# An attention and feed-forward block: a reordered first stage, and the last batch's projection in fp16 passes

## What was changed

First stage. (1) The first chunk's projection starts with the first k-half of `xnT` copied, and the high halves of x are copied after both; the product that sums the weight maxima moves from ahead of the projection to behind its first tile. (2) `wg` is cast by GpSimd and `wu` by ScalarE, where it was VectorE and GpSimd. (3) VectorE does `gated(c, 0)` ahead of the four `add_ffn`. (4) GpSimd does `keep_values(c)` after two `low_hid`, where c is not 0. (5) The last chunk's down product does all of its high passes ahead of the low ones.

Second stage. The late tiles are now 21 and 23, and tile 22 is the one in the last pair; the last batch's quotients are split in fp16 halves (`osplit`), the front on GpSimd and the back on VectorE, and each fp32 product becomes three fp16 ones. These passes are spread in ones to threes over slots of the last two pairs. The sums of a pair get a semaphore of their own. Loads and stores are reordered on SyncE. The `wlast` products alternate between the upper and lower rows, and the final additions take two tiles at a time.

```diff
-LATE_AT = {6: 22, 11: 23}
-FRONT_AT = {0: 2, 1: 3, 2: 4, 4: 5, 7: 6, 8: 7, 13: 0, 14: 1}
+LATE_TILES = (PAIRS - LAG - 1, PAIRS - LAG + 1)
+LATE_BANK = 3
+LATE_AT = {(PAIRS - 2, 12): (0, range(0, 2)), (PAIRS - 2, 13): (0, range(2, 4)), (PAIRS - 2, 14): (0, range(4, 6)),
+           (PAIRS - 1, 6): (1, range(0, 1)), (PAIRS - 1, 7): (1, range(1, 3)), (PAIRS - 1, 8): (1, range(3, 4)),
+           (PAIRS - 1, 9): (1, range(4, 6))}
+FRONT_AT = {(PAIRS - 2, 7): range(0, 2), (PAIRS - 2, 8): range(2, 3), (PAIRS - 2, 9): range(3, 5),
+            (PAIRS - 2, 10): range(5, 6), (PAIRS - 2, 11): range(6, 8), (PAIRS - 2, 15): range(8, 10),
+            (PAIRS - 1, 0): range(10, 12), (PAIRS - 1, 1): range(12, 14), (PAIRS - 1, 2): range(14, 15),
+            (PAIRS - 1, 5): range(15, 18), (PAIRS - 1, 11): range(18, 20),
+            (PAIRS - 1, 12): range(20, 22), (PAIRS - 1, 13): range(22, 24)}
+LAST_ORDER = [t for n in range(CT) for t in (n, n + CT)]
+PAIR_ORDER = [0, 2, 1, 3]
...
             def store_o(p, slot):
                 sp.dma_start(sums[slot % 2], osb[slot % 2][DH:DH + 32 * (PER_STEP - 1) + 1:32, :]
-                             ).then_inc(o_stored[slot % 2], 16)
+                             ).then_inc(sums_in[slot % 2], 16)
...
             def slot(p, j, load, rows):
-                if p == PAIRS - 2:
-                    sp.wait_ge(inv_stored[0], 16 * QH * (PAIRS - RING) // 2)
-                    load_last(0, front_in)
...
+                if p == PAIRS - RING:
+                    for k in range(2):
+                        sp.wait_ge(inv_stored[k], 16 * QH * (p // 2))
+                    load_last_o(0, front_in)
+                    load_last_inv(0, front_in)
...
             p = PAIRS - 1
-            sp.wait_ge(divided, CREDIT + p - LAG)
-            load_tile(*tile_of(p - LAG + 1)[0:2], (p - LAG + 1) % 2)
+            sp.wait_ge(divided, CREDIT + LOOP_TILES)
+            load_tile(*tile_of(LOOP_TILES + 1)[0:2], (LOOP_TILES + 1) % 2)
+            store_res(*tile_of(LATE_TILES[0]))
             store_o(p - 1, p - 1)
-            sp.wait_ge(divided, CREDIT + p - LAG + 1)
-            load_tile(*tile_of(p - LAG + 2)[0:2], (p - LAG + 2) % 2)
             store_inv(p - 1, p - 1)
-            store_res(*tile_of(p - LAG))
...
+            load_last_o(1, back_in)
...
+            load_last_inv(1, back_in)
...
@@ TensorE
+                    if c == 0 and t == 1:
+                        sum_maxima()
                     for k in range(KD):
+                        if c + t == 0:
+                            pe.wait_ge(xT_copied, k + 1)
...
+            def last_pass(t, g, rows, i):
+                tok = slice(t % CT * P, (t % CT + 1) * P)
+                pe.matmul(last_out(t), osplit[t // CT][0:rows, g, i // 2, tok], (wo_lo if i == 1 else wo_hi)[0:rows, g, :],
+                          start=(g + i + t % 2 == 0), stop=False)
             def project_back(t):
-                pe.matmul(last_out(t), olast[t // CT][0:BACK_ROWS, 1, t % CT * P:(t % CT + 1) * P], wo[0:BACK_ROWS, 1, :],
-                          start=False, stop=False)
+                for i in range(3):
+                    last_pass(t, 1, BACK_ROWS, i)
...
             for t in range(CT):
-                down_most(last, t)
+                down_high(last, t)
+            for t in range(CT):
+                down_low(last, t)
             for t in range(CT):
                 down_rest(last, t)
...
-            pe.wait_ge(back_divided, CPB)
+            pe.wait_ge(back_split, 2 * CPB)
...
-            for t in range(BT):
+            for t in LAST_ORDER:
...
@@ ScalarE
             for k in range(KD):
                 copy_first_x(k)
+            for k in range(KD):
+                high_first_x(k)
...
                     high_x(c + 1)
+                if c == 0:
+                    whole_up()
...
@@ VectorE
-            dve.tensor_copy(wg[:, :, :], int_g).then_inc(wg_ready, 1)
...
+                gated(c, 0)
                 if c:
                     for t in range(CT):
                         add_ffn(c - 1, t)
-                gated(c, 0)
...
-                dve.wait_ge(o_stored[slot % 2], 16 * (PER_STEP + 1) * pairs_before(p, slot))
+                dve.wait_ge(sums_in[slot % 2], 16 * pairs_before(p, slot))
...
-            divide_last(0, front_in, front_divided)
+            add_late(LATE_TILES[0])
             invert(PAIRS - 2, RING - 2)
-            for n in range(LOOP_TILES, (BATCH - 1) * BT):
-                add_late(n)
-            divide_last(1, back_in, back_divided)
+            add_late(LATE_TILES[1])
+            divide_back()
...
@@ GpSimd
-                keep_values(c)
                 if c == 0:
+                    keep_values(0)
                     low_x(1)
                 for j in range(KH):
                     low_hid(c, j)
+                    if c and j == 1:
+                        keep_values(c)
...
+            n = LAST - LAG
+            divide(n, n % 2)
+            divide_front()
+            add_tile(n, n % 2, n)
+            split_max(PAIRS - 1, RING - 1)
```

More of the change, by code:

```diff
@@ L211, in build @@
         olast = [carve(HG * CHUNK, F32, "p (g n) -> p g n", side, g=HG) for _ in range(2)]
-        ilast = [carve(HG * CHUNK, F32, "p (g n) -> p g n", side, g=HG) for _ in range(2)]
+        ilast_room = [carve(HG * CHUNK, F32, None, side) for _ in range(2)]
+        ilast = [r.rearrange("p (g n) -> p g n", g=HG) for r in ilast_room]
+        osplit = [r.bitcast(FP16).rearrange("p (g s n) -> p g s n", g=HG, s=2) for r in ilast_room]
         rlast = carve(BT * DIM, F32, "p (t d) -> p t d", side, t=BT)
@@ L227, in build @@
         wg_ready = sem("wg_ready")
-        wud_ready = sem("wud_ready")
+        wu_ready = sem("wu_ready")
+        wd_ready = sem("wd_ready")
         stats_done = sem("stats_done")
@@ L286, in build @@
         o_stored = [sem(f"o_stored{i}") for i in range(2)]
+        sums_in = [sem(f"sums_in{i}") for i in range(2)]
         inv_done = sem("inv_done")
@@ L307, in build @@
         back_divided = sem("back_divided")
+        front_split = sem("front_split")
+        back_split = sem("back_split")
         wlast_set = sem("wlast_set")
@@ L348, in with_tile, with tile_in_pair @@
             return p >= LAG
+        def tile_in_pair(p):
+            return p - LAG + (p + 1 == PAIRS)
         def pair_base(p):
@@ L459, in store_res @@
             def store_res(b, t, n, k):
-                if isinstance(n, int) and n >= LOOP_TILES:
-                    sp.wait_ge(late_done, n - LOOP_TILES + 1)
+                if n in LATE_TILES:
+                    sp.wait_ge(late_done, LATE_TILES.index(n) + 1)
                 else:
-                    sp.wait_ge(res_done, n + 1)
+                    sp.wait_ge(res_done, min(n + 1, LOOP_TILES))
                 sp.dma_start(out_t[bass.ds(b, 1), :, bass.ds(t, 1), :].rearrange("o p t d -> p (o t d)"),
@@ L505, in _, with load_last_o @@
                         load_pair(p, p)
-            def load_last(g, landed):
+            def load_last_o(g, landed):
                 rows = P if g == 0 else BACK_ROWS
@@ L512, in load_last, with load_last_inv @@
                     sp.dma_start(olast[k][0:rows, g, :], o_d[BATCH - 1, g, 0:rows, tok]).then_inc(landed, 16)
+            def load_last_inv(g, landed):
+                rows = P if g == 0 else BACK_ROWS
+                for k in range(CPB):
+                    tok = slice(k * CHUNK, (k + 1) * CHUNK)
                     src = inv_groups[BATCH - 1, g, 0:rows // DH, tok]
@@ L554, in _ @@
             slot(p, p, False, True)
+            sp.wait_ge(divided, CREDIT + LOOP_TILES - 1)
+            load_tile(*tile_of(LOOP_TILES)[0:2], LOOP_TILES % 2)
             p = PAIRS - 1
-            sp.wait_ge(divided, CREDIT + p - LAG)
-            load_tile(*tile_of(p - LAG + 1)[0:2], (p - LAG + 1) % 2)
+            sp.wait_ge(divided, CREDIT + LOOP_TILES)
+            load_tile(*tile_of(LOOP_TILES + 1)[0:2], (LOOP_TILES + 1) % 2)
+            store_res(*tile_of(LATE_TILES[0]))
             store_o(p - 1, p - 1)
-            sp.wait_ge(divided, CREDIT + p - LAG + 1)
-            load_tile(*tile_of(p - LAG + 2)[0:2], (p - LAG + 2) % 2)
             store_inv(p - 1, p - 1)
-            store_res(*tile_of(p - LAG))
+            for k in range(2):
+                sp.wait_ge(o_stored[k], 16 * PER_STEP * (PAIRS // 2 - k))
+            load_last_o(1, back_in)
             for k in range(2):
                 sp.wait_ge(inv_stored[k], 16 * QH * (PAIRS // 2 - k))
-            load_last(1, back_in)
-            for n in range(LOOP_TILES, (BATCH - 1) * BT):
-                store_res(*tile_of(n))
-            for k in range(4):
+            load_last_inv(1, back_in)
+            store_res(*tile_of(tile_in_pair(p)))
+            store_res(*tile_of(LATE_TILES[1]))
+            for n, k in enumerate(PAIR_ORDER):
                 two = slice(2 * k, 2 * k + 2)
-                sp.wait_ge(last_res, 2 * k + 2)
+                sp.wait_ge(last_res, n + 1)
```

(120 more changed lines are left out.)

21 lines of the change are left out of this document (5 added, 16 removed).

## The program it belongs to

```python
x: (4, 1024, 256) f32; 16 heads of 16; hidden 768
xn = layernorm(x)
q = rotary(xn @ Wq) * 16 ** -0.5
kv = rotary(xn @ Wkv)                    # keys and values are the same
attn = softmax(q @ kv.T) @ kv            # for each batch and head
ffn = (silu(xn @ wg.T) * (xn @ wu.T)) @ wd.T   # int weights / 127
return x + attn @ Wout + bout + ffn
```

## The kernel as it stood

| | us |
|---|---|
| median of 3 runs (825.84 to 827.42) | 826.01 |
| time of the profiled execution | 825.99 |
| its span in the profile | 824.1 |
| PE busy | 796.4 (97%) |
| DVE busy | 743.5 (90%) |
| ACT busy | 691.3 (84%) |
| POOL busy | 272.5 (33%) |

### One profiled run, no edit

How to read it: one execution, slowest core, us unless ns; L and a number is a source line. 1 busy time by engine, 2 the same in 40 slices (tenths; PEclk the granted TensorE clock), 3 DMA queues, 4 the chain that set the end, 5 groups by cost and what they waited for, 6 DMA issues and landing times.

```text
span 824.1 us, 19134 instructions
## 1 busy us (share of the span) xinstructions
PE 796.4 (97%) x7316; PEld 295.5 (36%) x7316; DVE 743.5 (90%) x893; ACT 691.3 (84%) x1270; POOL 272.5 (33%) x502
## 2 busy tenths in 40 slices
PE   4998999998999999999999999999999999999997
PEld 2354555554323333333333333333333333333234
DVE  5898888887999999999999999999999999999702
ACT  5665555545999999999999999999999999999982
POOL 3797888885020100001222222222222222222210
PEclk9999999999999999999999999999999999999999
DMA  9666554445011111112112222122222122222322
GB/s 311 146 151 149 128 117 109 108 104 122 23 30 36 31 31 30 32 39 52 50 49 54 56 57 50 50 53 53 55 58 54 49 51 53 59 53 51 87 70 74
DMA packets 111680, 60.55 MB, mean 73 GB/s; under 512 B 71372, under 2 KB 101900, under 8 KB 111588
## 3 DMA queue, kind: packets, MB, share of 16 engines
q1 hardware_dynamic: 111588, 59.32, 28.5%
HBM read 28.57 MB, written 16.90 MB: 55 GB/s over the span
## 4 chain that ended last, share of the span: by engine, by line
PE 85%; POOL 4%; ACT 3%; DVE 3%; issue 3%; DMA 1%; SPq 0%; DVEq 0%; ACTq 0%; POOLq 0%
PE ps L756 33%; PE ps L773 18%; PE ps L738 15%; PE ps L633 7%; PE ps L647 3%; ACT arena L1018 2%; POOL arena L1348 1%; DVE negmax L1180 1%; DMA arena<-w_up_dram 1%; PE ps L610 1%; PE ps L612 1%; PE ps L611 1%; PE ps L682 1%; PE ps L784 1%; POOL side L1339 1%
## 5 line engine op out<-in xcount | busy, mean ns | idle before, releaser
L1180 DVE TENSOR_REDUCE negmax<-ps 128x2 f32<-128x1024 f32 x512 | 588.9, 1215 | 6.2 <-PE ps L773 5.8
L1018 ACT ACTIVATE arena<-ps 128x512 f32<-128x512 f32 x1024 | 555.3, 595 | 31.8 <-PE ps L738 10.0
L756 PE MATMUL ps<-arena 128*32 128x256 f32 x4072 | 326.5, 392 | 2.4 <-issue 2.2
L738 PE MATMUL ps<-qs,ks 51*128 51x512 f16 x1024 | 197.8, 382 | 3.3 <-ACT arena L1018 2.1
L773 PE MATMUL ps<-ks,qs 48*128 48x512 f16 x972 | 189.4, 386 | 0.1
L756 PEld LDWEIGHTS ps<-arena 128*32 128x32 f32 x4072 | 80.4, 107 | 128.3 <-issue 127.2
L773 PEld LDWEIGHTS ps<-ks,qs 48*128 48x128 f16 x972 | 46.5, 92 | 195.5 <-DVE negmax L1180 143.4
L1453 POOL TENSOR_TENSOR arena<-arena,x_all 128x256 f32<-128x256 f32 x22 | 16.0, 728 | 230.4 <-ACT arena L1039 230.4
L633 PE MATMUL ps<-arena,side 128*128 128x512 f16 x384 | 88.9, 380 | 3.3 <-DVE side L1125 3.3
L738 PEld LDWEIGHTS ps<-qs,ks 51*128 51x128 f16 x1024 | 50.7, 93 | 77.1 <-ACT arena L1018 43.6
L1382 POOL TENSOR_TENSOR mparts<-rowmax,munit 128x16 f16<-128x16 f32 x32 | 7.1, 222 | 210.4 <-DVE rowmax L1190 210.4
(11 more groups left out here) (118 smaller groups left out, 519.2 us busy)
## 6 DMA issues: line engine op xcount, KB each, us to landing
parts_d<-arena SPq DMA_DIRECT2D x64, 128.0 KB
x_all<-x_dram SPq DMA_DIRECT2D x8, 512.0 KB, 8.9
qs<-parts_d SPq DMA_DIRECT2D x64, 64.0 KB, 1.9
ks<-parts_d SPq DMA_DIRECT2D x64, 64.0 KB, 1.9
o_d<-arena SPq DMA_DIRECT2D x124, 32.0 KB
arena<-o_d SPq DMA_DIRECT2D x24, 128.0 KB
arena<-inv_d SPq DMA_DIRECT2D x48, 64.0 KB
out_dram<-arena SPq DMA_DIRECT2D x24, 128.0 KB, 1.8
```

The costliest lines, as they stand in the source:

```text
L738: mm = pe.matmul(ps[:, score_bank(place(p, kt, 2 * half + a)), :], ks[ring][top:top + ROWS, kt * P:(kt + 1) * P], qs[ring][top:top + ROWS, ...
L756: mm = pe.matmul(ps[32 * j:32 * j + 32, 7, cols], vstage[pl % 2][:, j % 2, kt, :], probs[PER_STEP * (kt % PBUF) + j][:, cols], start=(kt = ...
L1018: act.activation(probs[PER_STEP * (kt % PBUF) + j], ps[:, score_bank(place(p, kt, j)), :], ACT.Exp).then_inc(exp_done, 1)
L1180: dve.tensor_reduce(negmax[pl % 2][:, h, :, kt], ps[:, bank:bank + 2, :], AX.X, ALU.max, negate=True).then_inc(max_done, 1)
```

## Forecast, written ahead of the run

In the last pair TensorE's fp32 projection was taken to interrupt ScalarE's exponentials. Gains of 3.5 (last pair), 0.9 and 0.5 (tail) and 1.5 (first stage, net) sum to 6.4 us, giving 819.6 us, between 816.8 and 822.8.

## Measured

The edit hardly moved the run time (-0.23%).

The changed kernel took 824.56 us (median of 20 runs, 822.55 to 826.5) against 826.0 us (20 runs, 825.28 to 827.9): ratio 0.9977, 95% interval 0.9969 to 0.9984. It is faster by 1.4 us by the medians (1.9 by the ratio) where 6.4 were forecast. Its runs spread over 4 us, those of the kernel before over 2.6.

The account below looks back on a forecast made before the run.

Parts of the forecast that it names:

- The gated product ahead of the additions: First stage, VectorE: gated product before the feed-forward additions removes two of TensorE's three waits for VectorE, 2 us gained.
- The sum of the weight maxima behind the first projected tile: First stage, slow start: summing behind a tile delays the rotary tables and the first gated product by about 1 us.
- The 1.3 us wait ahead of the sum: First stage, start: removing this wait is of no use, as the projection isn't what ends last.
- The last chunk's high halves first: First stage, last chunk: about half of TensorE's 1.3 us wait for the high halves should go, 0.6 us gained.
- The last two pairs: Second stage: fp16 passes replace the fp32 projection, much moves a pair earlier; 3.5 of ScalarE's 4.8 idle us gained.
- The tail: Behind the last slot: back projection as fp16 passes gains about 0.9 us, alternating wlast products and fewer additions perhaps 0.5.
- The passes of the back: Behind the last slot: last four tiles 1.92 us in fp32, 1.3 as twelve passes; with two tiles ahead, about 0.9 gained.
- The back's split on VectorE: Last pair: the added splits fill VectorE while it is idle and should just be done in time.
- the split that comes too late: Feared slower way: back's split, about 2 us longer on VectorE behind DMAs, comes after the last slot; time about 827 us.
- the first chunk's delay: Feared slower way, with the late split: first chunk's delay runs through all chunks, the gain is spent waiting; about 827 us.

## Review

### Why the prediction missed: the first stage's sign

The forecast was 819.6 us, with 816.8 as its lower and 822.8 as its upper bound; the kernel took 824.56. The main cause is one step: the forecast said that doing the first gated product ahead of the four feed-forward additions on VectorE would remove two of TensorE's waits and give 2 us. With that one order put back, and all else of the change kept, the kernel took 819.25 us, 5.3 us less. By the traces the new order cost 0.41 us in chunk 2, 0.38 in chunk 3, 0.81 in each of chunks 4 to 6 and 1.26 in chunk 7, 4.5 us in all (chunk lengths of the changed kernel less those with the order put back, one profiled execution each); the rest of the 5.3 us lies within what single runs differ by.

The first stage ended 3.6 us later than in the kernel before, and the traces split this into four parts: 4.5 us for that order, 1.5 for chunks 0 and 1 together (the projection of chunk 2 started at 59.66 against 58.12 us), less 1.26 gained in chunk 7 and 1.15 in chunk 2.

- **The gated product ahead of the additions: +2 us forecast, -4.5 us by the traces.** The forecast read the wait list, where TensorE waited three times for VectorE's gated product, and took it that VectorE got to it too late because of the additions. But what the gated product waits for is ScalarE's silu: in the kernel before the additions ended as the silu did, so they were free. After the change VectorE sat idle 1.18 us for the silu, began the gated product 0.06 us earlier in the chunk, and did the additions (1.4 us) behind it, in time that the row maxima needed; those came 0.93 us later and TensorE waited 0.74 us for them in each of chunks 4 to 6. In the kernel before, the three waits for the gated product were in chunks 0, 1 and 2. Chunk 0 has no additions, and in chunks 1 and 2 the new order shortened the waits only from 0.68 and 1.01 us (with the old order put back) to 0.54 and 0.97, which is 0.2 us where 2 were forecast. Chunks 3 to 6 had no wait of TensorE at all, so the order had nothing to win there and much to lose. The forecast did not look at the waits one by one.
- **The sum of the weight maxima behind the first projected tile: -1 us forecast; by the medians about -1.1.** With the sum ahead of the projection again the kernel took 823.42 us, against 824.56, which fits the forecast, though the intervals overlap and the size isn't settled. The profiled executions differ by 2.75 us, and more goes into that than the late sum: the sum came 3.1 us later than in the kernel before (15.99 against 12.88 us), two subtractions on VectorE then took 1.26 us longer beside a GpSimd cast, TensorE waited 2.43 us for the first gated product, and behind that wait the granted clock was down to the lower of its two levels (1.2 of 2.4 GHz) for some 3 us, in two of three profiled executions with this order. The forecast had neither the cast nor the clock, so the agreement in size is in part luck. The 1.3 us wait ahead of the sum that went with it was of no use, as forecast.
- **The last chunk's high halves first: +0.6 us forecast, 1.26 by the trace, then lost.** TensorE's wait of 1.3 us for ScalarE is gone in the changed kernel, but a wait of 1.26 us for the maxima, from the order of the additions, stands in the same chunk: 30.41 us before and after. With the additions put back ahead of the gated product it took 29.15 us: the whole wait was gained, and not half of it. No run undid this piece by itself.
- **The later copy of the values on GpSimd: not counted.** It gave 0.7 us in chunk 2 of the changed kernel (24.48 us, and 25.19 with it put back) and 1.15 us with the additions back (24.07 against the 25.22 of the kernel before; this counts all the rest of the change too). It isn't seen in the time: 824.08 us with the copy put back.
- **The last two pairs: 3.5 us forecast, 3.3 measured.** From the last pair's first slot to the end of the last values it took 21.4 us, against 25.4; of this 0.7 was given back in the pair before, whose last nine slots took 1.20 us each with the added passes, where they had taken 1.12.
- **The tail: 1.4 us forecast, 1.0 measured** (from the end of the last values to the end of the span, 12.6 us before and 11.65 after). The passes of the back took 2.85 us where the fp32 products had taken 3.95, 1.1 gained where 0.9 were forecast. The sixteen products with `wlast` fell from 2.96 to 2.00 us, but the additions on VectorE are what ends last there: they began 1.16 us behind the start of these products in both kernels, and took 2.72 us instead of 2.94. So the two together gave 0.2 us where 0.5 were forecast, and the small products that turn and spread the last pair's sums, between the back's passes, took 0.3 more. The back's split on VectorE ended at 811.74 us, 0.2 us ahead of the point at which TensorE wanted it: in time, as forecast, but with hardly anything to spare. With the additions of the first stage put back ahead of the gated product the split ended at 806.66 us and was itself on the chain of work that ended last.

The new second stage with the first stage as in the kernel before took 821.46 us against 826.07, where the forecast's terms for it (3.5 + 0.9 + 0.5) give 821.2. Of the two ways in which the forecast feared a slower time, the split that comes too late did not happen, and the first chunk's delay did run on: chunk 2 started 1.5 us late (of which 1 us can be chance, as chunks 0 and 1 vary by that much with the same code), and the later chunks don't make up a delay. Two kernels with the additions put back started chunk 2 at 58.71 and 56.66 us, and took 22.5 us for each of chunks 3 to 6. With both the additions and the sum put back and all the rest of the change kept, the kernel took 818.47 us against 825.59: 7.1 us, more than the 6.4 of the forecast, from a change without the order that was to give 2 of them. The forecast's own terms for the first stage (2 + 0.6 - 1) make 1.6, where it wrote 1.5.

### What to carry to other kernels

When engine X waits for a product of engine Y, look at what ended Y's own idle time before moving the product ahead in Y's order: if Y waits for a third engine, whatever it does meanwhile is free, and moved behind the product it lands on whoever comes next. Read a wait total by its single waits: three waits in three of eight chunks don't pay for an order that acts in all chunks, and the chunks without any wait are the ones with something to lose. A piece that pays in its own chunk can be hidden by a new wait in the same chunk, as the last chunk's 1.26 us were, so a change of many parts is understood only with its parts put back one by one.

### What the runs showed of the hardware

The granted clock of TensorE fell in the middle of the first chunk's work, behind an idle of 2.4 us, in some executions. In the changed kernel TensorE was idle 2.43 us before 29.27 us; windows of 30 to 36 us (us, busy us of PE, PEld, DVE, ACT, POOL, granted clock, DMA share, GB/s):

```profile
30.00:32.00 2.00, 2.00 (x8) 0.78 (x7) 1.23 (x7) 2.00 (x4) 2.00 (x3) 0.63 0.49 93
32.00:34.00 2.00, 2.00 (x7) 0.67 (x6) 1.56 (x4) 0.73 (x3) 2.00 (x2) 0.52 0.49 95
34.00:36.00 2.00, 2.00 (x11) 0.94 (x10) 1.34 (x2) 1.06 (x4) 2.00 (x3) 1.00 1.07 198
```

The 32 products behind the idle took 8.75 us, against 7.07 in the kernel before. In the changed kernel with the additions put back ahead of the gated product the idle was 2.42 us, the clock was 0.50 from 30 to 32 us and the products took 8.75 us again. With the copy of the values put back it was 2.54 us, the clock stayed at 1.00 and they took 7.07 us. In the other four kernels the wait at this place was 0.65 to 1.15 us and the clock stayed at 1.00. So the same place costs the clock in some executions and not in others. What decides it isn't shown: the two executions in which it fell had also an idle of 1.27 and 1.55 us about 6 us earlier, and the one in which it stayed had 0.31 us there. Nor does it explain the changed kernel's spread of 4 us: of its 20 runs the twelve with a mean granted clock of 0.995 to 0.997 took 824.15 us on average, and the eight with 0.999 or 1.000 took 824.85. The Trainium skill ("TensorE: Matmul & The Clock Gate", What's actually happening) says that a gate sets the array's clock by how busy TensorE has recently been. The trace agrees, by the 0.52 behind the idle.

At the start the fp32 products were issued at half their later rate. TensorE's weight loads in the kernel before, one per product pass (start, duration):

```profile
17.71 0.34 PEld L606 LDWEIGHTS ps<-wqkv,arena 128*128 128x128 f32 x1 [0.52 <-issue]
18.56 0.34 PEld L606 LDWEIGHTS ps<-wqkv,arena 128*128 128x128 f32 x1 [0.52 <-issue]
...
20.59 0.19 PEld L606 LDWEIGHTS ps<-wqkv,arena 128*128 128x128 f32 x1 [0.24 <-issue]
21.01 0.19 PEld L606 LDWEIGHTS ps<-wqkv,arena 128*128 128x128 f32 x1 [0.24 <-issue]
```

They are 0.85 us apart up to about 19 us and 0.43 after, although the granted clock is shown as 1.00 in both stretches. In the changed kernel the tile of four passes ahead of the sum took 3.5 us there (12.45 to 15.99 us); at the later spacing it would take 1.7, an estimate from four times 0.43.

Two subtractions on VectorE with both inputs in SBUF took 2.55 us in the changed kernel, while GpSimd cast `wd`, and 1.29 us in the kernel before, where no GpSimd work ran beside them. With the additions put back they took 2.55 us again, beside a cast that began 0.5 us behind them, and with the copy of the values put back 1.29 us, as the cast began only 1.0 us behind them. VectorE in the changed kernel, and then GpSimd:

```profile
18.00 2.55 DVE L1150 TENSOR_TENSOR arena<-arena 128x512 f16<-128x512 f32 x2
...
18.52 1.50 POOL L1388 CAST side<-arena 128x1536 f16<-128x1536 int32 x1 [4.57 <-DMA arena<-w_down_dram]
```

The Trainium skill ("SBUF — State Buffer", SBUF: two separate sides) says that a VectorE operation with two inputs in SBUF and a GpSimd one that reads SBUF share a port pair, which the one that starts first holds for its whole instruction. The trace agrees: the two took 1.26 us longer, and GpSimd's cast lasted 1.50 us. This is a part of why the rotary work began 2.3 us later (20.48 against 18.21 us).
